# Heads' ends of an attention stage: ScalarE copies the values' bank, GpSimd takes the power minus one of the sums and multiplies, in place of VectorE on PSUM

## What was changed

The reciprocal and the product leave VectorE. ScalarE copies all of bank 6 to one of four SBUF buffers (`us`) after the exponential two tiles behind the head's last one; the next head's first matmul into bank 6 waits for that copy. GpSimd raises the 64 x 512 sums to the power of a tile of minus ones and multiplies the values by the result. The store of a pair, and ScalarE's first Silu of the feed-forward, wait for GpSimd's product.

```diff
@@ buffers
-        rden = arC[:, 3072:3584]
+        us = [arC[:, 3072 + b * 512: 3584 + b * 512] for b in range(4)]
+        neg1 = arC[:, 5632:6144]
+        rden = [arC[half * LR:(half + 1) * LR, 5120:5632] for half in (0, 1)]
@@ TensorE
                     if kt == 0 and hu > 0:
-                        pe.wait_ge(*v_u.at(hu - 1))
+                        pe.wait_ge(*a_u.at(hu - 1))
@@ VectorE
-            def head_end(hu):
-                n, half = divmod(hu, 2)
-                u, d = half * LR, (1 - half) * LR
-                ve.wait_ge(*p_pv.at((hu, 31)))
-                ve.reciprocal(rden[u:u + LR, :], bank(6)[d:d + LR, :]).then_inc(*v_own.up(("rden", hu)))
-                ve.wait_ge(*v_own.at(("rden", hu)))
-                if half == 0 and n >= 2:
-                    ve.wait_ge(*d_u[n % 2].at(n - 2))
-                ve.tensor_tensor(ub[n % 2][u:u + LR, :], bank(6)[u:u + LR, :], rden[u:u + LR, :], op=ALU.mult).then_inc(
-                    *v_u.up(hu))
...
-                hu, r = divmod(g - P2_LAG - 34, 32)
-                if r == 0 and 0 <= hu < 64:
-                    head_end(hu)
@@ ScalarE
+                hu, r = divmod(g2 - 34, 32)
+                if r == 0 and 0 <= hu < 64:
+                    ac.wait_ge(*p_pv.at((hu, 31)))
+                    if hu >= 4:
+                        ac.wait_ge(*g_u.at(hu - 4))
...
+                    ac.activation(us[hu % 4], bank(6), AF.Copy).then_inc(*a_u.up(hu))
...
-            ac.wait_ge(*v_u.at(63))
+            ac.wait_ge(*g_u.at(63))
@@ GpSimd
+            def head_end(hu):
+                n, half = divmod(hu, 2)
+                u, d = half * LR, (1 - half) * LR
+                gp.wait_ge(*a_u.at(hu))
...
+                if half == 0 and n >= 2:
+                    gp.wait_ge(*d_u[n % 2].at(n - 2))
+                if hu >= 2:
+                    gp.wait_ge(*g_u.at(hu - 2))
+                gp.tensor_tensor(rden[half], us[hu % 4][d:d + LR, :], neg1[d:d + LR, :], op=ALU.pow).then_inc(*g_r.up(hu))
+                gp.wait_ge(*g_r.at(hu))
+                gp.tensor_tensor(ub[n % 2][u:u + LR, :], us[hu % 4][u:u + LR, :], rden[half],
+                                 op=ALU.mult).then_inc(*g_u.up(hu))
...
-                if r == 0 and 0 <= hu < 64 and hu % 2 == 1:
-                    u_store(hu // 2)
+                if r == 0 and 0 <= hu < 64:
+                    head_end(hu)
+                    if hu % 2 == 1:
+                        u_store(hu // 2)
```

More of the change, by code:

```diff
@@ L227, in build @@
         v_own, v_nrm, v_xq, v_tr, v_m = sig("v_own"), sig("v_nrm"), sig("v_xq"), sig("v_tr"), sig("v_m")
-        v_max, v_negm, v_u, v_tern = sig("v_max"), sig("v_negm"), sig("v_u"), sig("v_tern")
+        v_max, v_negm, v_tern = sig("v_max"), sig("v_negm"), sig("v_tern")
         v_mul, v_hs, v_hq, v_y = sig("v_mul"), sig("v_hs"), sig("v_hq"), sig("v_y")
@@ L232, in build @@
         a_w, a_lat, a_q, a_exp, a_misc = sig("a_w"), sig("a_lat"), sig("a_q"), sig("a_exp"), sig("a_misc")
-        a_sil, a_th, a_ht = sig("a_sil"), sig("a_th"), sig("a_ht")
+        a_sil, a_th, a_ht, a_u = sig("a_sil"), sig("a_th"), sig("a_ht"), sig("a_u")
+        g_u, g_r = sig("g_u"), sig("g_r")
         by_iter = pro_plan()
@@ L531, in inner_turned @@
                 if tc == 0 and g == 0:
-                    pe.wait_ge(*v_u.at(63))
+                    pe.wait_ge(*a_u.at(63))
                 elif tc == 0 and g == 1:
@@ L904, in scalar_program @@
                     shared_out(e)
+                hu, r = divmod(g2 - 34, 32)
[3 more added lines that the diff above has]
+                        ac.wait_ge(*g_u.at(hu - 4))
+                    elif hu == 0:
+                        ac.wait_ge(*a_tq.at(NTC - 1))
+                        ac.wait_ge(*a_abs.at(NW - 1))
+                        ac.wait_ge(*v_xq.at(NTC - 1))
+                    ac.activation(us[hu % 4], bank(6), AF.Copy).then_inc(*a_u.up(hu))
             ac.wait_ge(*p_pv.at((63, 31)))
@@ L1007, in w_store @@
                     *d_ws[j % 2].up(j, 16))
+            def head_end(hu):
+                n, half = divmod(hu, 2)
+                u, d = half * LR, (1 - half) * LR
+                gp.wait_ge(*a_u.at(hu))
+                if hu == 0:
+                    gp.wait_ge(*p_lat.at(7))
+                    gp.wait_ge(*p_tr.at(("wkv",)))
+                if half == 0 and n >= 2:
[6 more added lines that the diff above has]
+                                 op=ALU.mult).then_inc(*g_u.up(hu))
             def u_store(n):
                 qb, p = divmod(n, 4)
-                gp.wait_ge(*v_u.at(2 * n + 1))
+                gp.wait_ge(*g_u.at(2 * n + 1))
                 gp.dma_start(out=u_d[p * 128:(p + 1) * 128, qb * 512:(qb + 1) * 512], in_=ub[n % 2]).then_inc(
@@ L1016, in gpsimd_program @@
                 w_load(j)
+            gp.wait_ge(*a_abs.at(NW - 1))
+            gp.memset(neg1, -1.0).then_inc(*g_r.up("neg1"))
+            gp.wait_ge(*g_r.at("neg1"))
             for g in range(POS):
```

## What the kernel has to compute

```python
xn = _layernorm(x)
# attention: 8 heads, keys and values from a shared latent of rank 64
q = (xn @ Wq.T).reshape(b, t, 8, 256)
kv_latent = xn @ Wkv_down.T                       # b, t, 64
k = (kv_latent @ Wk_up.T).reshape(b, t, 8, 256)
v = (kv_latent @ Wv_up.T).reshape(b, t, 8, 256)
attn = softmax(einsum('bqhd,bkhd->bhqk', q, k) / 16)
out = einsum('bhqk,bkhd->bqhd', attn, v).reshape(b, t, 2048) @ Wo.T
# feed-forward: weights rounded to -1, 0, 1 times a scale, activations to 8 bits
ffn = bitlinear(silu(bitlinear(xn, w_gate)) * bitlinear(xn, w_up), w_down)
return x + out + ffn
```

## Where the time went without the edit

| | |
|---|---|
| time, median of 3 | 4028.51 us |
| profiled execution, its own time | 4026.0 us |
| its span (core 3, the slowest of 8) | 4024.5 us |
| spans of the 8 cores | 3999.4 to 4024.5 us |
| mean granted TensorE clock of the cores | 0.886 to 0.900 |
| busy over the span | PE 80%, DVE 60%, ACT 49%, POOL 7% |
| chain that ended last, largest shares | PE 71%, DVE 11% (L724 5%, L739 4%), issue 6%, ACT 4% |

### Profiler output for the unedited kernel

How to read it: one execution, slowest core, us unless ns; L and a number is a source line. 1 busy time by engine, 2 the same in 40 slices (tenths; PEclk the granted TensorE clock), 3 DMA queues, 4 the chain that set the end, 5 groups by cost and what they waited for, 6 DMA issues and landing times.

```text
span 4024.5 us, 54117 instructions; the slowest of 8 cores (3999.4 to 4024.5 us)
## 1 busy us (share of the span) xinstructions
PE 3238.6 (80%) x15860; PEld 1345.6 (33%) x15860; DVE 2397.1 (60%) x2586; ACT 1963.1 (49%) x3147; POOL 278.0 (7%) x439
## 2 busy tenths in 40 slices
PE   1244677878787777878787778899999999699999
PEld 0132222222222222222222222444444444344444
DVE  4465887787888787788878784344444444311111
ACT  2687365666666666666666666344444444300000
POOL 1111000000000000000000000000000000011111
PEclk9566688888888888888888888999999999899999
DMA  6798111111111111111111320321121212454444
GB/s 142 221 276 220 40 43 34 43 40 36 41 37 39 43 36 40 43 35 41 41 35 41 96 72 9 101 53 40 44 49 40 53 40 50 126 150 143 145 144 122
DMA packets 414865, 306.18 MB, mean 76 GB/s; under 512 B 341824, under 2 KB 366400, under 8 KB 414592
## 3 DMA queue, kind: packets, MB, share of 16 engines
q0 software_dynamic: 55152, 176.84, 15.2%
q1 hardware_dynamic: 351120, 117.48, 11.8%
q10 hardware_dynamic: 8320, 8.39, 0.6%
HBM read 223.64 MB, written 88.08 MB: 77 GB/s over the span
## 4 chain that ended last, share of the span: by engine, by line
PE 71%; DVE 11%; issue 6%; DMA 6%; ACT 4%; SPq 1%; POOL 0%; DVEq 0%; ACTq 0%; POOLq 0%
PE psF L526 13%; PE psF L565 11%; PE psF L556 11%; PE psF L503 11%; PE psF L597 11%; PE psF L517 8%; DVE arC L724 5%; DVE smf L739 4%; PE psF L419 2%; DMA arC<-Wg 2%; ACT arB L902 2%; PE psF L483 2%; PE psF L539 1%; PE psF L587 1%; DMA arC<-Wd 1%
## 5 line engine op out<-in xcount | busy, mean ns | idle before, releaser
L902 ACT ACTIVATE arB<-psF 128x512 bf16<-128x512 f32 x2048 | 1142.8, 596 | 773.0 <-PE psF L503 766.0
L739 DVE TENSOR_REDUCE smf<-psF 128x2 f32<-128x1024 f32 x1024 | 1226.2, 1222 | 365.0 <-PE psF L517 349.2
L526 PE MATMUL psF<-arB 128*128 128x512 bf16 x2048 | 811.3, 413 | 239.5 <-DVE sw L728 239.1
L503 PE MATMUL psF<-arB 128*128 128x512 bf16 (+1 forms) x2048 | 816.0, 401 | 124.5 <-ACT arB L902 116.6
L517 PE MATMUL psF<-arB 64*128 64x512 bf16 x2048 | 427.9, 414 | 89.6 <-DVE smf L739 88.5
L565 PE MATMUL psF<-arB 128*128 128x512 bf16 x2048 | 485.5, 380 | 8.9 <-DMA arB<-wuT_d 8.9
L556 PE MATMUL psF<-arA,arB 128*128 128x512 bf16 x2048 | 485.0, 380 | 0.1
L597 PE MATMUL psF<-arB,arA 128*128 128x512 bf16 x2048 | 451.1, 381 | 29.0 <-DMA arB<-wdT_d 26.4
L783 DVE TENSOR_TENSOR arC<-psF,arC 128x512 f32<-128x512 f32 x256 | 176.9, 691 | 487.7 <-PE psF L565 473.3
L940 ACT ACTIVATE arC<-psF,smf 128x512 f32<-128x512 f32 x256 | 175.8, 687 | 496.7 <-PE psF L556 496.7
L526 PEld LDWEIGHTS psF<-arB 128*128 128x128 bf16 x2048 | 195.1, 100 | 521.6 <-issue 460.9
(11 more groups left out here) (108 smaller groups left out, 2020.1 us busy)
## 6 DMA issues: line engine op xcount, KB each, us to landing
arC<-Wg POOLq DMA_DIRECT2D x64, 512.0 KB, 5.4
arC<-Wu POOLq DMA_DIRECT2D x64, 512.0 KB, 5.2
arC<-Wd POOLq DMA_DIRECT2D x64, 512.0 KB, 5.4
hqT_d<-p1b SPq DMA_DIRECT2D x32, 1024.0 KB, 6.2
arA<-hqT_d SPq DMA_DIRECT2D x32, 1024.0 KB, 10.7
arC<-x SPq DMA_DIRECT2D x32, 512.0 KB, 6.0
arC<-x POOLq DMA_DIRECT2D x32, 512.0 KB, 10.2
y<-arC POOLq DMA_DIRECT2D x32, 512.0 KB, 9.9
```

Of the source, the lines that this page charges most:

```text
L503: pe.matmul(bank(4 + g2 % 2), latE[half][0:rows, kt * 128:(kt + 1) * 128], qe(qb, p, half)[0:rows, :], start=True, stop=True).then_inc(*p_ ...
L526: pe.matmul(bank(6), latV[hu % 2][:, kt, :], pT[(32 * hu + kt) % 8], start=(kt == 0), stop=(kt == 31)).then_inc(*p_pv.up((hu, kt)))
L739: ve.tensor_reduce(mx[n % 2].rearrange("pp (x c) -> pp c x", c=8)[:, c, j * 2: j * 2 + 2], bank((k1 % 2) * 2, 2).rearrange("pp (h k) -> pp ...
L902: ac.activation(pT[g2 % 8], bank(4 + g2 % 2), AF.Exp).then_inc(*a_exp.up(g2))
```

## A guess before measuring

The prediction took the attention stage as bound by engines coupled through small PSUM buffers, none full, with VectorE last at each head's end. Gains of 200, 30 and 80 us make 310: 4028 - 310, about 3720 us, between 3630 and 3870.

## Measured

Run time went up by 86.3%.

| | before | after |
|---|---|---|
| time, median | 4027.52 us | 7508.45 us |
| profiled span of the slowest core | 4024.5 us | 7506.9 us |
| spans of the 8 cores | 3999.4 to 4024.5 us | 7483.0 to 7506.9 us |
| attention stage, us a head | 32.10 | 86.33 |

The ratio is 1.863 (95% interval 1.857 to 1.869): 3481 us more. The last row is the distance of first and last start of the reciprocal, (2522.3 - 500.3) / 63, or of the power, (5934.2 - 495.7) / 63. The 54.2 us more a head, times 64, are 3471 us; nearly all of the loss is there. The times are medians of four executions each.

What follows compares the result with a forecast made beforehand.

Steps and rivals of the forecast that it cites:

- That power and product stay under about 26 us a head: GpSimd, attention stage: off the path while power and product stay under about 26 us a head; the power had no row.
- The way to slower: GpSimd's power costs say 40 us, sets the pace at about 41 us a head, kernel near 4630 us; slower 0.15.
- Four buffers between: Between ScalarE's copy and GpSimd: four buffers, named with the condition of about 26 us a head for GpSimd.
- No wait for bank 6 behind ScalarE's copy: At a head's end: copy issued some three tiles before bank 6 is needed, no wait, only 0.6 us more in exponentials.
- 310 us gained if GpSimd keeps up: Attention stage: total gain 310 us, from 4028 to about 3720 us, with GpSimd off the path.
- 200 from the wait: At each head's end: TensorE's wait of 3.7 us a head, less 0.6 us for the copy; net 3.1, 200 us.
- 30 from VectorE's backlog: Behind each head's end: VectorE's backlog goes, put at 0.5 us a head, 30 us.
- 80 from the clock: TensorE's matmuls: granted clock rises from 0.87; half of some 2.4 us a head lost in slow matmuls, 80 us.
- VectorE's remaining work of about 24 us a head: VectorE, attention stage: at about 3630 us its remaining work, about 24 us a head, nears its limit.
- Below its limit the power is free: GpSimd, attention stage: its work is off the path while power and product stay under about 26 us a head.

## Afterwards

### Why the prediction was wrong: the power was left without a price

The forecast was 3720 us (3630 to 3870), with 0.82 for faster. The kernel takes 7508 us, 86% more than before. The main cause is one instruction: GpSimd's power of a 64 x 512 tile takes 82.17 us, 64 times, where a head had 32.1 us before. With a product in the power's place, and everything else of the change kept, the kernel took 3713 us; with the power on half the columns (41.26 us) 4894 us; on a quarter (20.80 us) 3730 us. (These three kernels leave the true reciprocal out, so their values are not normalised.)

- **That power and product stay under about 26 us a head.** This is the step that failed: they take 83.4 us. No row of the kernel before had a power on GpSimd, the forecast said so, and still gave that side 0.82. It should have been a bet on an unknown duration, with a range as wide as the possible durations. The Trainium skill (GPSIMD Engine Reference, "4.1 Engine selection") advises against GpSimd for elementwise add, mul and max, and calls it about twice as slow as VectorE for operations with two inputs. The trace agrees for the product: 1.25 us on GpSimd, against 0.69 us on VectorE from the same SBUF buffers. The page's row doesn't name the power, and its factor can't be carried over: against VectorE's reciprocal, which it replaces, the power is 82.17 / 3.36 = 24 times slower.
- **The way to slower** (a power longer than a head sets the pace, 40 us giving 4630 us) was the right mechanism with too small a size. Its formula, power plus about one us a head, also left out GpSimd's other work: measured, a head takes the power plus 4.2 us (86.33 - 82.17), for the product and the transfers that GpSimd issues.
- **Four buffers between** were meant as protection. They weren't what held the kernel: ScalarE waited for one of them 8.8 us in all. The loads and stores of the feed-forward's ternary weights, issued by GpSimd in order behind the powers, held VectorE 64 us and ScalarE 50 us at a time. Buffers bridge a delay, not a lasting excess.
- **No wait for bank 6 behind ScalarE's copy.** (Bank 6 is the PSUM bank of the values and sums.) Right: TensorE's idle time ahead of the values' matmul fell from 239.5 us to 3.2 us with the change, and to 3.4 us with a product in place of the power.
- **310 us gained if GpSimd keeps up** (200 from the wait, 30 from VectorE's backlog, 80 from the clock). The sum was right: 319 us with the product. So were its parts as TensorE shows them: over 63 heads, with the power on a quarter of the columns, its idle time fell by 227 us and its busy time, for the same matmuls, by 84 us, at a granted clock of 0.95 instead of 0.87. What the forecast had too small is VectorE's part. With the copy alone, and reciprocal and product still on VectorE, 200 us were gained: the wait for bank 6 went, but TensorE's wait for the row maxima rose from 89.6 to 212.1 us. Taking the work off VectorE brought the other 118 us, not 30. That the copy alone gave the 200 us of the first term is partly luck, since by estimate they hold most of the clock's gain too: TensorE's busy time was only 14 us longer there (1515 us) than with the product (1501 us), in two traces that lack about as many matmul records each.
- **VectorE's remaining work of about 24 us a head**, from which the range got its lower end, was added up too high: 323 of 400 us busy, less 4.1 us a head, is 21.4 us, and 21.1 was measured with the product. Nothing of the outcome hangs on it.
- **Below its limit the power is free.** Nearly right: with 20.80 us of power GpSimd was busy 361 of 400 us, and a head took 27.16 us, against 27.12 us with a 1.26 us product, on the slowest cores. Behind the last head it does cost: the feed-forward's first work on ScalarE waited 26.5 us for GpSimd, and TensorE 7.8 to 11.2 us for ScalarE.

### What to carry to other kernels

Before work moves to an engine, price each instruction on that engine, by function and not by shape; one without a price deserves its own measurement, or a forecast that stays open. The limit to compare with is the new period of the others less all else that the engine does: here 27.1 - 4.2 = 22.9 us, which at 0.16 us a column is an estimate of about 140 columns of power a head. An engine that issues transfers for others in order makes them wait as soon as it runs behind; the four buffers for its own results did not help here. And the last piece of work on a slower engine ends later, which whatever starts next must wait for, even where the pace is kept. The better part of such a change may be its smallest piece: ScalarE's 0.6 us copy, which frees the PSUM bank, alone gave 200 of the 319 us, with no power on GpSimd at all.

### What the runs showed of the hardware

- GpSimd's power goes by the columns of a partition, not by the number of elements: 82.17 us for 64 x 512, 41.26 for 128 x 256, 20.80 for 128 x 128. A line through the three, an estimate, has 0.16 us a column and about 0.3 us fixed. The same 64 x 512 product takes 1.26 us there, 65 times less.
- Its time is steady: 82.14 to 82.17 us over 64 heads with different sums, and 20.76 to 20.80 us for 128 x 128 where VectorE is busy 321 of 400 us beside it. VectorE's maxima took 1.22 us with and without it.
- VectorE's reciprocal of 64 x 512 takes 3.35 us from SBUF and 3.36 from PSUM, five times its product of that size (0.69 us).
- The longer TensorE waited at a time, the lower was its granted clock between 1400 and 1800 us: 0.63 with the change (single waits up to 67 us in the attention stage), 0.76 with half the columns (24 us), 0.87 before (4.9 us), and 0.95 to 0.96 in the three fastest kernels (3.0 us or less).
